# Reordering the side work of a selective-scan kernel between the scan's chunks, and one ScalarE step of its second stage

## The edit

Five moves in the first stage and one in the second; nothing is computed differently. On ScalarE in pair 5 the high part of u is copied between the two squares, and the tap of the convolution comes ahead of the y copy; the decays of slot 13 run ahead of the sigmoid; part 5 of the decays takes one state more and part 6 one less. B's projection moves on TensorE from pair 3 to pair 4 (its copy on ScalarE with it), and the third y sum, before split over pairs 4 and 5, is done whole in pair 5. In the second stage `move_xf` comes ahead of `norm1` on ScalarE.

```diff
-    PART = (0, 3, 10, 16, 22, 27, 29, 32, 42, 48, 54, 60, 64)
+    PART = (0, 3, 10, 16, 22, 27, 30, 32, 42, 48, 54, 60, 64)
...
# ScalarE, first stage
                     if c == 0 and now:
                         exp_dt(0)
+                    if c == 5 and now:
+                        split_u(0)
+                        split_u(1)
                     new_decays(B * c)
...
                     if c == 1 and soon:
                         norm2()
+                    if c == 5 and soon:
+                        conv_tap()
...
                     if c == 3 and now:
                         log_dt(1)
+                    if c == 4 and now:
                         move_bc()
                     if c == 4 and soon:
                         move_xin(0)
                         move_xin(1)
-                    if c == 5:
-                        if now:
-                            split_u(0)
-                            split_u(1)
-                        if soon:
-                            conv_tap()
                     if c == 6:
                         if inside(i, 3):
                             deviations(i + 3)
+                        new_decays(B * c + 1)
                         if soon:
                             sigmoid(0)
                             sigmoid(1)
                             sigmoid(2)
-                    new_decays(B * c + 1)
+                    else:
+                        new_decays(B * c + 1)
# TensorE, first stage
-                def bc_proj():
+                def c_proj():
                     pe.wait_ge(s_xnt, DT2 * (f1 + 1 if inside(i, 2) else NT))
                     for k in range(EG):
                         te.matmul(p_c[0:N, 0:B * T], w_bc[:, k, N:2 * N], xconv[:, k, :], start=(k == 0), stop=(k == EG - 1))
+
+                def b_proj():
                     for b in range(B):
...
                         if now:
-                            bc_proj()
+                            c_proj()
                     if c == 4:
+                        if now:
+                            b_proj()
                         if soon:
                             in_proj(0)
                             in_proj(1)
-                        if old:
-                            gather_y(2, 0, 8)
                     if c == 5:
                         if now:
                             turn_u()
                         if old:
-                            gather_y(2, 8, N)
+                            gather_y(2, 0, N)
# ScalarE, second stage
                 if has(j):
                     norm2(j)
+                    move_xf(j)
                 if has(j + 1):
                     norm1(j + 1)
-                if has(j):
-                    move_xf(j)
```

## What the kernel has to compute

```python
xn = layernorm(layernorm(x), in_alpha, in_beta)
x_in, z = split(xn @ in_proj_w.T + in_proj_b)              # 512 channels each
x_conv = silu(causal_conv4(x_in) + conv_b)
B, C = split(x_conv @ x_proj_w.T + x_proj_b)               # 16 states each
dt = clip(softplus(x_conv @ dt_proj_w.T + dt_proj_b), 1e-4, 10)
for t in range(2048):                                      # per batch and channel
    h = exp(clip(dt[t] * A, -10, 0)) * h + dt[t] * x_conv[t] * B[t]
    if t % 16 == 15: h = h * min(1, 10 / norm(h))
    y[t] = sum_n(C[t] * h) + D * x_conv[t]
x1 = x + layernorm(xn_0 + (y * silu(z)) @ out_proj_w.T + out_proj_b)   # xn_0: layernorm(x)
xk, xr = token-shift mixes of layernorm(x1)
out = x1 + sigmoid(xr @ W_r.T) * (relu(xk @ W_k.T)**2 @ W_v.T)
```

## The kernel as it stood

| what | value |
|---|---|
| median of 3 runs | 1566.93 us (1566.4 to 1566.96) |
| profiled execution | 1566.61 us, span 1564.7 us |
| VectorE (DVE) busy | 1292.3 us, 83% |
| TensorE (PE) busy | 1177.4 us, 75% |
| ScalarE (ACT) busy | 997.7 us, 64% |
| GpSimd (POOL) busy | 738.6 us, 47% |
| mean granted TensorE clock | 0.855 |

### One profiled run, no edit

The page is one execution under the profiler, slowest core; times in us unless marked ns, Lnnn a source line. Parts: engine busy times, 40 slices in busy tenths (PEclk is TensorE's granted clock), DMA queues, the critical chain, the costliest instruction groups (busy, mean ns, idle before and its releaser), DMA issues. The chain is left out here.

```text
span 1564.7 us, 19822 instructions
## 1 busy us (share of the span) xinstructions
PE 1177.4 (75%) x5440; PEld 965.0 (62%) x5440; DVE 1292.3 (83%) x1932; ACT 997.7 (64%) x2452; POOL 738.6 (47%) x427
## 2 busy tenths in 40 slices
PE   2453869695959595959595959595968696799986
PEld 1342757484847484748484848484847586677775
DVE  2479898989888888888889888888899865888885
ACT  3767676767666766676767666757666413777774
POOL 0036556564736374747474746474746661111110
PEclk8765888797978797979697979697979798999998
DMA  2242232314141314141314141414040453344410
GB/s 75 56 90 57 75 74 70 82 62 90 55 97 48 91 52 96 48 96 48 96 48 102 41 105 39 109 34 115 22 109 18 106 183 109 130 156 154 150 53 27
DMA packets 80245, 127.71 MB, mean 82 GB/s; under 512 B 22160, under 2 KB 44304, under 8 KB 80144
## 3 DMA queue, kind: packets, MB, share of 16 engines
q1 hardware_dynamic: 80144, 126.67, 30.0%
HBM read 71.04 MB, written 29.62 MB: 64 GB/s over the span
## 5 line engine op out<-in xcount | busy, mean ns | idle before, releaser
L316 POOL TENSOR_TENSOR sb_decay<-sb_decay,sb_c_ring 128x1024 f32<-128x1024 f32 x254 | 593.3, 2357 | 516.7 <-DVE sb_inj L889 516.7
L903 DVE TENSOR_TENSOR_SCAN sb_decay<-sb_decay,dbx 128x1024 f32<-128x1024 f32 x256 | 571.5, 2274 | 12.5 <-DVE dbx L892 1.0
L644 PE MATMUL p_y<-sb_decay,sb_ident 128*128 128x256 f32 x1920 | 450.5, 392 | 10.9 <-ACT sb_yo L453 10.9
L471 ACT ACTIVATE sb_decay<-sb_dt,sb_a_neg 128x256 f32<-128x256 f32 x1024 | 426.8, 496 | 0.0
L644 PEld LDWEIGHTS p_y<-sb_decay,sb_ident 128*128 128x128 f32 x1920 | 371.6, 196 | 69.8 <-ACT sb_yo L453 13.7
L580 PE MATMUL dbx<-sb_bd,sb_stack 48*128 48x256 f32 x1024 | 192.3, 323 | 223.8 <-DVE sb_decay L903 213.3
L580 PEld LDWEIGHTS dbx<-sb_bd,sb_stack 48*128 48x128 f32 x1024 | 149.9, 208 | 272.0 <-DVE sb_decay L903 237.9
L487 ACT ACTIVATE sb_sq<-sb_decay 128x64 f32<-128x64 f32 x256 | 78.6, 307 | 290.1 <-DVE sb_decay L903 288.4
L815 DVE TENSOR_SCALAR sb_decay<-sb_decay 128x768 f32<-128x768 f32 (+2 forms) x192 | 169.4, 882 | 27.7 <-ACT sb_decay L471 20.7
L593 PE MATMUL p_a<-sb_xconv,sb_w_dt 128*128 128x256 f32 x256 | 93.2, 527 | 74.4 <-DVE sb_xconv L782 74.4
L593 PEld LDWEIGHTS p_a<-sb_xconv,sb_w_dt 128*128 128x128 f32 x256 | 64.5, 264 | 92.9 <-DVE sb_xconv L782 40.8
(11 more groups left out here) (128 smaller groups left out, 1608.0 us busy)
## 6 DMA issues: line engine op xcount, KB each, us to landing
sb_c_ring<-c_d SPq DMA_DIRECT2D x128, 256.0 KB, 4.2
sb_stack<-sb_stage_hi SPq DMA_DIRECT2D x128, 66.0 KB, 2.4
sb_stack<-sb_stage_lo SPq DMA_DIRECT2D x128, 66.0 KB, 2.4
xc_d<-sb_xconv SPq DMA_DIRECT2D x16, 512.0 KB, 2.6
sb_stack<-sb_stage_hi SPq DMA_DIRECT2D x128, 64.0 KB, 2.3
y_d<-sb_yo SPq DMA_DIRECT2D x16, 512.0 KB, 3.2
sb_decay<-xc_d SPq DMA_DIRECT2D x16, 512.0 KB, 3.7
sb_decay<-y_d SPq DMA_DIRECT2D x16, 512.0 KB, 4.7
```

The lines of the kernel that those rows point to most:

```text
L316: pl.tensor_tensor(h, h, cc, ALU.mult).then_inc(s_p, 1)
L471: ins = sc.activation(decay[1 - par][:, :, :, m * CH:(m + 1) * CH], dt[:, e, :].rearrange("p (b c t) -> p b c t", b=B, t=CH), ACT.Exp, sca ...
L644: ins = te.matmul(p_y[:, 0:B * T], ident[:, :], decay[1 - par][:, :, :, m * CH:(m + 1) * CH], start=(n == 0), stop=(n == N - 1))
L903: v.tensor_tensor_scan(hh, hh, dbx[:, b, :], 0.0, ALU.mult, ALU.add).then_inc(s_scan, 1)
```

## Expected

VectorE was taken to bound the first stage, ScalarE's chain the second: 1567 - 46 (first-stage waits) - 8 (second stage) = 1513 us, likely 1501 to 1535.

## Timing with the edit

Run time went down by 3.1%.

The changed kernel takes 1518.09 us (median of four runs, 1515.73 to 1523.52) against 1566.95 us: 48.9 us less, a ratio of 0.9692 (95% interval 0.9664 to 0.972). The profiled execution took 1515.73 us.

A forecast was written before the change was run, and what follows sets the result against it.

The forecast's parts named there:

- VectorE as the bound: First stage: VectorE's rows follow almost without a gap, so the change is worth what it takes out of its waits.
- Each wait to be priced by its row: First stage: VectorE's waits in pairs 3, 5 and 7 give 3.2 us a tile, about 46 us in all.
- the square behind the sigmoid: Pair 7: VectorE's 1.46 us wait for a square behind sigmoid and decays on ScalarE mostly goes, 1.3 us a tile.
- 0.9 for the high part of u: Pair 5: copied between the two squares, it is ready before VectorE asks, so the 0.90 us wait goes.
- Injections, "this wait should go", 1.0 us a tile: Pair 3: B moves behind the injections, so VectorE's 1.19 us wait goes, counted as 1.0 us a tile.
- Second stage, 0.57 us a tile: ScalarE: the turned tile's copy fits into the 1.84 us wait for the norm's factors; 8 us over 15 tiles.
- The way to slower: Pair 6: third y sum takes twice 7.2 us at lower clock, VectorE waits 5.7 us, kernel near 1595 us; slower 0.04.

## Afterwards

### Why the prediction was right, and where it was short

The forecast was 1513 us, 46 us out of VectorE's waits in the first stage and 8 us out of ScalarE's chain in the second. The kernel took 1518.1 us, 48.9 us less than before.

**Main cause.** VectorE sets the time of the first stage, and the change takes 51.0 us of waits out of it: its waits for the squares that ScalarE makes fell from 35.3 to 14.3 us, for the injections (TensorE's products into which VectorE adds the carried state) from 32.4 to 15.6 us, for the high part of u from 13.2 us to nothing. VectorE's clips of the decays got 9.7 us longer in sum, and the stage got 44.3 us shorter. What follows it got 5.0 us shorter in the profiled runs; with the second stage's part alone the kernel took 7.9 us less. That 44.3 us came out so near to the 46 forecast is in part luck: the waits gave more than they were priced at, and the longer clips, which the forecast did not have, took some of it back.

**VectorE as the bound: right.** VectorE's work is nearly what it was (1292.3 us busy before, 1297.0 after). Within the stage its idle time fell by 50.1 us and its busy time grew by 5.8, which makes the 44.3 us.

**Each wait to be priced by its row: right for the whole, wrong for a part.** The forecast took 1.3 us a tile for the square behind the sigmoid, 0.9 for the high part of u and 1.0 for the injections, as if each stood by itself. In the whole change they came to 21.0 / 14 = 1.5, 13.2 / 15 = 0.9 and 16.8 / 15 = 1.1 us. Alone they did not: with only the decays ahead of the sigmoid the kernel took 12.6 us less, with only u's high part early 11.1 us less, and in both VectorE's wait for the injections rose, from 32.4 to 42.3 and to 41.0 us.

That a faster VectorE simply asks TensorE sooner is not what the traces mainly show. In front of pair 4, where B (in pair 3) is ahead of the injections, the waits rose by only 2.6 and 0.7 us; most of the rise stands in tiles in which TensorE's granted clock had fallen, above all in front of pair 5, where half of the third y sum (in pair 4) is ahead of the injections: there VectorE waited in four tiles before and in seven and nine in these two kernels, all of them at a mean clock of 0.83 to 0.90 in pair 4. The whole change takes this half of the y sum out of pair 4 as well as B out of pair 3. Although the clock in pair 4 is below 0.9 in nine of tiles 1 to 14 there, the wait in front of pair 5 is left in the last tile alone (1.4 us).

Yet this move alone, B later and the y sum whole in pair 5, made the kernel 22.1 us slower, since ScalarE's y copy, ahead of the copy of u's high part, then waited for the later y sum and VectorE stood 49.4 us in front of the low part (13.2 before). With u's high part early and B and the y sum later together the kernel took 22.2 us less. Of the 48.9 us, 22.2 belong to this pair and 7.9 to the second stage; 48.9 - 22.2 - 7.9 = 18.8 us are left for the decays ahead of the sigmoid, against 12.6 alone. This split is by difference; no run took the decays alone out of the whole change.

**Injections, "this wait should go", 1.0 us a tile: gross right, net mis-sized.** The wait went, but it had kept VectorE's clip of the decays in pair 4 behind GpSimd's placing of B (its copy into the tile that TensorE reads). Without it the clip starts while the placing still runs and takes 1.7 to 1.8 us in all 15 tiles, where it took 0.94 to 1.13 us in 14 of them before; the clips grew by 9.7 us in sum, 0.65 us a tile, so of the 16.8 us that this move took out of the waits about 7 are left. The first tile, in which VectorE had not waited there, had its clip at 1.77 us already before the change. In a kernel with B and the y sum later alone, holding the placing until VectorE had summed the squares of pair 4 brought this clip back to 0.94 us, and the next one, which then met the placing, went from 0.81 to 1.68 us. The Trainium skill, page "SBUF — State Buffer", section "SBUF: two separate sides", says that VectorE and GpSimd share a pair of SBUF ports as an exclusive lock: between a GpSimd instruction and one of VectorE that runs in a two-port mode or has two inputs in SBUF, whichever starts first holds the pair for its whole instruction, and the other is blocked. The trace agrees: in the changed kernel the clip ended 0.81 us after the placing, a little less than its 0.95 us alone, and with the placing held, the placing itself, begun beside VectorE's product u (two inputs in SBUF), took 1.97 instead of 1.06 us. That the clip runs in a two-port mode no row shows.

**Second stage, 0.57 us a tile: right in mechanism, a little large.** The forecast was that the 0.57 us copy of the turned tile fits into ScalarE's wait for the norm's factors. It did, and the tile came down from 14.17 to 13.71 us, 0.46 us: the copy had overlapped the end of the norm, so that the table load behind them started 1.59 us after the norm before and 1.11 us after. VectorE's 1.64 us wait for the turned tile did not become time won: it turned into 1.35 us in front of the gate, because the table load and the sigmoid on ScalarE still come after the norm.

**The way to slower: real, but small here.** The forecast feared that VectorE waits in front of pair 6 behind the whole y sum, if that takes twice its 7.2 us at a lower granted clock. In tiles 1 to 14 the clock was lower there in six (0.79 to 0.85 on the mean of the sum), but the sum took 8.3 to 9.0 us and not 14, and VectorE waited in three of the six, 3.7 us together. The worse harm of the later y sum, through the y copy on ScalarE, was not foreseen; the change avoids it by copying u's high part first.

### What to carry to other kernels

Where one engine is the bound, a reordering is worth the waits that it takes out of that engine's timeline; read each from its row, then ask which engine is next to be late once the bound engine comes sooner, and which in-order queue puts a ready copy behind one that now comes later. Parts of such a change are not to be timed one by one and added: here one part alone cost 22.1 us and the pair saved 22.2. A wait may also be keeping two engines off a shared resource, so look at what runs beside the instruction behind it. And before a wait for TensorE is put down to the order of the work, compare the granted clock of the tiles that have it with that of the tiles that do not.

### What was not expected of the hardware

- A clip on VectorE (SBUF to SBUF, 128 x 1536) that starts during GpSimd's placing of B takes 1.68 us instead of 0.95, and the scans, whose second input lies in PSUM, take 2274 ns each before and after although GpSimd's multiplies run beside them.
- The changed kernel varies more from run to run, and with TensorE's granted clock: 1515.73, 1516.63, 1519.55 and 1523.52 us at a mean clock of 0.864, 0.861, 0.854 and 0.852. The kernel before stayed between 1566.4 and 1568.3 us in its runs beside it. Its time does not depend less on the clock: straight lines through the runs give about 0.6 us for 0.001 of mean clock in both (an estimate, from 26 runs of the kernel before beside the experiments and these four). It is the clock that varies more, 0.853 to 0.858 in those 26 runs against 0.852 to 0.864 here; why, no run shows.
- TensorE's mean clock went with the order of work: with u's high part early alone it was 0.840 to 0.847 in four runs, against 0.853 to 0.858 in the 26 of the kernel before.
